# Two pairs of batches as two chains half a layer apart, in a four-layer attention and mixture-of-experts kernel

## Chip, cores and metric

The kernel runs on one core of one Trainium2 chip. The metric is the device time of one launch in microseconds (us); lower is better.

## What is computed

The input x has 4 batches of 512 tokens of 128 channels, the context 4 x 32 tokens. Four layers follow, each an attention over the context and a feed-forward part, both added to x, both on a layer-normalised x:

```
x = x + L0_xattn(ln(x), ctx)      # 16 heads of 8, mask
x = x + L0_ffn(ln(x))             # 8 experts, top 2, gelu, 128 -> 512 -> 128
x = x + L1_xattn(ln(x), ctx)      # one head, biases
x = x + L1_ffn(ln(x))             # 8 experts, top 2, relu, 128 -> 256 -> 128, biases
x = x + L2_xattn(ln(x), ctx)      # 16 heads of 64, a query sees every 128th key: one number per head for
                                  # the first 32 queries of a batch, the mean of the values for the others
x = x + L2_ffn(ln(x))             # 8-bit activations, ternary weights, depthwise conv of 3 taps, silu
x = x + L3_xattn(ln(x), ctx)      # 16 heads of 8, mask, biases
x = x + L3_ffn(ln(x))             # 8 experts, top 2, silu(g) * u, 128 -> 2 x 512 -> 128
```

## The kernel before

x stays in SBUF as 16 tiles of 128 tokens (X), 4 tiles a batch. A half is 8 tiles, two batches. Every engine has a program of its own, written in the order in which it runs, and waits on semaphores; nothing reorders them.

- **Attention of layers 0 and 3** (attention): a pipeline over 16 tiles. PE makes the scores (L1502 and a mask matmul), DVE takes the maximum and subtracts (L877, L878), ACT takes the exponential (L617), PE transposes (L1522), multiplies with the values (L1533), DVE normalises (L895, L896), PE transposes and projects (L1545, L1554), DVE adds to X (L884) and takes the statistics for the next normalisation (L888).
- **Layer normalisation** (ln_stats, ln_aggregate, ln_rstd, ln_scale): all on DVE; the reciprocal root is a chain of 12 small dependent operations (L791 to L799) for all the tiles of a call; the result goes to XNR (L804), which PE transposes (L1488) and ACT copies to XT (L605).
- **Router** (router, logits, ranks), once for each half: 8 logit matmuls, a chain of some 40 small DVE operations, with rank matmuls between, that gives each token's two slots (slot_i, L962), the expert of each slot tile (eid_i, L969), and the gates.
- **Experts** (experts): POOL scatters the 16 tiles-by-choice of a half by 16 indirect DMAs (L539) to DRAM, sorted by expert, in 23 slot tiles a half, 46 a layer. For each slot tile t, SP loads it (L383), PE transposes it (L1600), multiplies it with the expert's up-projection (L1612), which POOL has copied to a ring of 4 (wcur, L571), ACT applies the function (L647), PE multiplies down (L1626), ACT copies (L655), SP stores (L389). PE's order is: transpose t + 3, up t + 2, down t. POOL scatters half 1 between the weight copies of tiles 3 to 18 and gathers half 0 back (L553, 16 indirect DMAs) between those of tiles 30 to 45. The programs are loops over 4 slot tiles (Fori), POOL's is written out.
- **Combine** (combine): DVE adds the gathered rows times the gates to X (L1002), first all first choices of a half, then all second choices.
- **Layer 1's attention** (attention1_scores, attention1_softmax, attention1_values) runs for one half at a time, **layer 2's** (setup2, masked_result, xattn2) for all four batches at once, the conv part (quantise_x, ffn2) over 16 tiles in pairs.

All tiles of a stage are done before the next stage but for the two halves of the router. A stage between experts begins when POOL has gathered half 1: `gather(1, 0, MOVES)` stands behind the last weight copy, and takes 16 DMAs in a row.

Of the kernel before, what the change touches and what calls it, by code (L numbers as in the profile page):

```python
# [8 lines left out]
I32 = mybir.dt.int32  # L9
# [24 lines left out]
SLOTS = GROUPS * NT  # L34
RING = 4
STEPS = SLOTS - 3
MOVES = TOPK * GT
LAG = 2 * RING
ROUNDS = STEPS // RING
# [11 lines left out]
RSQRT_SEED = float(0x5F3759DF)  # L51
assert GT == E == 2 * PAD

# [6 lines left out]
def turn_of(n, q):  # L60

    return B * n + q if n not in (2, 3) else 2 * B + q // GB * 2 * GB + (n - 2) * GB + q % GB


# [5 lines left out]
]  # L70


def build(nc, p0, p1, p3, cols, rows, bias, x, mask0, mask3, fc0, pj0, fc1, pj1, fc3, pj3,
          wkv, wq2, wout2, w1t, w2t, cw, out):
    ctx = ExitStack()
    with ctx:
# [69 lines left out]

        with nc.sbuf_tensor("bias_rows", [P, E * D], BF16) as bias_rows:
            pass
# [23 lines left out]
        l1_max = sb("l1_max", [P, TILES], F32)  # L172
        l1_sum = sb("l1_sum", [P, TILES], F32)
# [11 lines left out]
        slot_i = sb("slot_i", [P, TOPK, TILES], I32)  # L185

# [3 lines left out]

# [18 lines left out]

        with ExitStack() as l2_tiles:  # L210
            def l2x(name, shape, dt=F32):
                return l2_tiles.enter_context(nc.sbuf_tensor(name, shape, dt))

            wkv_s = l2x("wkv_s", [P, 2 * INNER])
            wq_s = l2x("wq_s", [P, INNER])
            wout_s = l2x("wout_s", [P, IC, D])
            kall = l2x("kall", [P, INNER])
            vall = l2x("vall", [P, INNER])
# [3 lines left out]
        WC = sb("WC", [P, E, 640], F32)  # L222

        wmean = sb("wmean", [P, 2, 4], F32)
        xrow = [sb(f"xrow{i}", [P, D], F32) for i in range(RING)]

        with ExitStack() as attention_tiles:
            def at(name, shape, dt):
                return attention_tiles.enter_context(nc.sbuf_tensor(name, shape, dt))

            rrow = at("rrow", [B, HK], F32)
            with nc.sbuf_tensor("rparts", [B, PARTS, HK], BF16) as rparts:
                pass
            XT = at("XT", [P, TILES, P], F32)

            with ExitStack() as routing_tiles:
                lg, second, cand, oh1, oh2, dl, place, pick = (
                    routing_tiles.enter_context(nc.sbuf_tensor(n, [P, GT, E], F32))
                    for n in ("lg", "second", "cand", "oh1", "oh2", "dl", "place", "pick"))
                le = routing_tiles.enter_context(nc.sbuf_tensor("le", [1, NT, E], F32))  # L240
            PR = at("PR", [P, 2, HK], F32)
            with nc.sbuf_tensor("PT1", [K, TILES, P], F32) as PT1:
                pass
            PT = at("PT", [P, 2, HC, P], F32)

        with ExitStack() as ffn_tiles:
            def ff(name, shape, dt):
                return ffn_tiles.enter_context(nc.sbuf_tensor(name, shape, dt))

            XQ = ff("XQ", [P, TILES, D], F32)
            xqh = ff("xqh", [P, 2, S + 2], F32R)
            xql = ff("xql", [P, 2, S + 2], F32R)
            zqT = ff("zqT", [P, 2, F2C, P], BF16)
# [3 lines left out]
        gb = [sb(f"gb{i}", [P, 4, P], F32) for i in range(2)]  # L259
        wcur = sb("wcur", [P, RING, 1024], F32)  # L260


        with nc.sbuf_tensor("kbd", [P, B, H, K], F32) as kbd:
            pass
        YG = [sb("YG0", [P, GT, D], F32)]
        Y = sb("Y", [P, RING, D], F32)

        kbd_rest = sb("kbd_rest", [P, B * H * K - (GT + RING) * D], F32)
        YG.append(sb("YG1", [P, GT, D], F32))
# [37 lines left out]
        gathered = [[sem(f"gathered{g}{k}") for k in range(TOPK)] for g in range(GROUPS)]  # L307
        x_loaded = [sem(f"x_loaded{i}") for i in range(RING)]
        ex_t, ex_xc, ex_w, ex_up, ex_act, ex_dn, ex_y = (
            sem(n) for n in ("ex_t", "ex_xc", "ex_w", "ex_up", "ex_act", "ex_dn", "ex_y"))  # L310
# [7 lines left out]
        x2_n, x2_t, x2_xl, x2_q, x2_m, x2_e, x2_o, x2_ot, x2_otc, x2_y, x2_yc, x2_mm, x2_added = (  # L318
            sem(n) for n in ("x2_n", "x2_t", "x2_xl", "x2_q", "x2_m", "x2_e", "x2_o", "x2_ot", "x2_otc", "x2_y", "x2_yc",
                             "x2_mm", "x2_added"))  # L320
        fs_sum, fs_mm, fs_ready = (sem(n) for n in ("fs_sum", "fs_mm", "fs_ready"))
# [3 lines left out]
        ex_mul = sem("ex_mul")  # L325
        experts_known = sem("experts_known")
        bias_split, bias_out, rows_out, in_key_rows, sel_ready, fs_read, fs_taps = (
            sem(n) for n in ("bias_split", "bias_out", "rows_out", "in_key_rows", "sel_ready", "fs_read", "fs_taps"))
        combined = sem("combined")
        mfill_clear, bias_clear, cb_clear = (sem(n) for n in ("mfill_clear", "bias_clear", "cb_clear"))  # L330
# [3 lines left out]
        UP1, DOWN1 = WC[:, :, 0:384], WC[:, :, 384:640]  # L334
        bias1 = UP1[:, :, 256:384].bitcast(BF16)
# [12 lines left out]
        def _(sp):  # L348
# [29 lines left out]
            def experts(layer):  # L378
# [19 lines left out]
                def half_of(t):  # L398
                    return t // NT
# [1348 lines left out]
```

## Time and profile before

| what | us |
|---|---|
| median of 3 runs (745.79 to 748.82) | 748.1 |
| the profiled execution, whole | 745.98 |
| its span, first to last instruction | 744.2 |
| PE / DVE / POOL / ACT busy | 550.2 / 357.0 / 306.4 / 239.9 |
| mean granted TensorE clock | 0.821 |

All rows of a trace are from the profiled execution; its time is 1.8 us more than its span. Busy time is the sum over an engine's instructions; overlapping ones are counted once. An arrow `out<-in` names what an instruction writes and reads. Of the clock, 1.00 is 2.4 GHz and 0.50 is 1.2 GHz.

### The profile page before, as it was taken

Reading aid. Unit: us, or ns where it says so; the run is one execution under the profiler, and the core shown is the slowest. Engines: PE = TensorE matmul, PEld = TensorE weight load, DVE = VectorE, ACT = ScalarE, POOL = GpSimd, SP = SyncE. Lnnn points to the kernel's source line nnn. Section 1 sums busy time; section 2 is a strip of 40 time slices with the busy share of each in tenths; the row PEclk is TensorE's granted clock in tenths of the full one; section 3 lists DMA queues with packets and bytes.
Section 4 is the critical chain, followed back from the end, with each engine's and each line's share of the span. In section 5 each row is a group of like instructions: output and inputs, shape, how many; then the busy total and the mean of one; then the engine's idle time right before and its main releaser. Section 6 shows DMA issues by size and latency. Waiting matters only on the chain.

```text
span 744.2 us, 13194 instructions
## 1 busy us (share of the span) xinstructions
PE 550.2 (74%) x3830; PEld 470.0 (63%) x3845; DVE 357.0 (48%) x1306; ACT 239.9 (32%) x615; POOL 306.4 (41%) x415
## 2 busy tenths in 40 slices
PE   4998539999854547999854099769960699999930
PEld 2676419999833537898423077547850699999930
DVE  6888840001439663002459958777786122222232
ACT  1453105555411103565200033335410233433310
POOL 6000177648370356867620000000007876467534
PEclk9999558999955557999966589979955799999975
DMA  9940013323220012443100340030001222122222
GB/s 283 300 134 2 7 52 101 97 70 104 80 66 7 20 52 74 125 120 107 32 25 1 109 131 1 1 113 1 1 1 46 61 75 65 45 63 67 58 67 63
DMA packets 74485, 52.65 MB, mean 71 GB/s; under 512 B 9339, under 2 KB 67620, under 8 KB 74285
## 3 DMA queue, kind: packets, MB, share of 16 engines
q1 hardware_dynamic: 68301, 39.58, 18.2%
q0 software_dynamic: 6144, 12.60, 5.7%
q8 instruction: 18, 0.29, 0.2%
q14 instruction: 22, 0.18, 0.1%
HBM read 32.71 MB, written 19.43 MB: 70 GB/s over the span
## 4 chain that ended last, share of the span: by engine, by line
PE 62%; DVE 19%; POOL 8%; issue 5%; DMA 3%; ACT 1%; POOLq 1%; another core or an unknown queue 0%; SPq 0%; DVEq 0%; ACTq 0%
PE bank L1612 21%; PE bank L1626 14%; PE bank L1445 5%; PE bank L1502 4%; PE bank L1533 4%; POOL xs L539 4%; PE bank L1600 2%; POOL YG L553 2%; POOL XNR L553 2%; PE bank L1522 2%; DVE XNR L804 2%; PE bank L1488 1%; DVE stats L780 1%; DVE mv L786 1%; PE bank L1343 1%
## 5 line engine op out<-in xcount | busy, mean ns | idle before, releaser
L539 POOL DMA_INDIRECT xs<-XNR,slot_i x96 | 93.9, 978 | 255.7 <-DVE slot_i L962 234.1
L1612 PE MATMUL bank<-xT,wcur 128*128 128x128 f32 x1288 | 178.0, 283 | 1.1 <-issue 0.2
L1612 PEld LDWEIGHTS bank<-xT,wcur 128*128 128x128 f32 x1288 | 162.8, 196 | 5.0 <-issue 2.7
L987 DVE TENSOR_TENSOR hT<-gb,bank 128x512 f32<-128x512 f32 x46 | 31.6, 687 | 107.7 <-ACT gb L647 107.7
L1002 DVE SCALAR_TENSOR_TENSOR X<-XNR,gates,X 128x128 f32<-128x128 f32 x48 | 14.7, 377 | 135.6 <-DMA XNR<-ys,slot_i 135.6
L571 POOL COPY wcur<-WA 128x512 f32 x92 | 56.1, 611 | 19.4 <-PE bank L1612 17.9
L553 POOL DMA_INDIRECT XNR<-ys,slot_i x48 | 47.0, 979 | 34.5 <-DMA ys<-Y 22.8
L647 ACT ACTIVATE hT<-bank 128x512 f32<-128x512 f32 (+1 forms) x92 | 45.1, 490 | 40.2 <-PE bank L1612 22.1
L1600 PE MATMUL bank<-ident,xrow 128*128 128x128 f32 x138 | 39.6, 288 | 24.9 <-DMA xrow<-xs 20.5
L553 POOL DMA_INDIRECT YG<-ys,slot_i x48 | 48.4, 1009 | 11.1 <-issue 10.8
L655 ACT ACTIVATE Y<-bank 128x128 f32<-128x128 f32 x138 | 38.2, 277 | 42.3 <-PE bank L1626 31.4
L642 ACT ACTIVATE xT<-bank 128x128 f32<-128x128 f32 x138 | 37.6, 273 | 40.4 <-PE bank L1600 38.5
L1626 PE MATMUL bank<-WA,hT 128*128 x368 | 48.3, 275 | 0.0
L1626 PE MATMUL bank<-WB,hT 128*128 x368 | 48.3, 275 | 0.0
L647 ACT ACTIVATE gb<-bank 128x512 f32<-128x512 f32 x46 | 27.5, 597 | 63.8 <-PE bank L1612 63.8
L1626 PEld LDWEIGHTS bank<-WA,hT 128*128 128x128 f32 x368 | 44.6, 192 | 0.0
L1626 PEld LDWEIGHTS bank<-WB,hT 128*128 128x128 f32 x368 | 44.6, 192 | 0.0
L1488 PE MATMUL bank<-ident,XNR 128*128 128x128 f32 x96 | 25.7, 441 | 22.5 <-DVE XNR L804 22.5
L571 POOL COPY wcur<-WB 128x512 f32 x46 | 28.1, 611 | 32.8 <-PE bank L1612 32.6
L605 ACT ACTIVATE XT<-bank 128x512 f32<-128x512 f32 x24 | 14.3, 597 | 72.5 <-PE bank L1488 72.5
L1600 PEld LDWEIGHTS bank<-ident,xrow 128*128 128x128 f32 x138 | 20.1, 147 | 27.3 <-issue 25.6
L1488 PEld LDWEIGHTS bank<-ident,XNR 128*128 128x128 f32 x96 | 17.5, 189 | 30.8 <-DVE XNR L804 23.7
(311 smaller groups left out, 1043.5 us busy)
## 6 DMA issues: line engine op xcount, KB each, us to landing
xrow<-xs SPq DMA_DIRECT2D x138, 64.0 KB
ys<-Y SPq DMA_DIRECT2D x138, 64.0 KB
WA<-in_fc_dram SPq DMA_DIRECT2D x16, 256.0 KB, 4.7
xs<-zeros SPq DMA_DIRECT2D x2, 1472.0 KB, 10.6
WA<-in_pj_dram SPq DMA_DIRECT2D x8, 256.0 KB, 6.0
WB<-in_fc_dram SPq DMA_DIRECT2D x8, 256.0 KB, 4.7
WB<-in_pj_dram SPq DMA_DIRECT2D x8, 256.0 KB, 6.2
xs<-XNR,slot_i POOLq DMA_INDIRECT x96, 2.3
```

The lines of the kernel that those rows point to most:

```text
L539: pool.indirect_dma_start(out=xs_dram[g], out_offset=bass.IndirectOffsetOnAxis(ap=slot_i[:, k, t:t + 1], axis=0), in_=XNR[:, t, :], in_off ...
L553: pool.indirect_dma_start(out=halves[k][:, j, :], out_offset=None, in_=ys_dram[g], in_offset=bass.IndirectOffsetOnAxis(ap=slot_i[:, k, t:t ...
L571: ins = pool.tensor_copy(wcur[:, t % RING, k * width:(k + 1) * width], w[:, bass.ds(e, 1), :].rearrange("p a f -> p (a f)"))
L642: act.activation(xT[s][:, :], bank[4 + s][:, 0:P], ACT.Copy).then_inc(ex_xc, 1)
L647: act.activation(dst[:, 0:nc_f, :], bank[s % 2][:, 0:f].rearrange("p (c t) -> p c t", c=nc_f), L["act"]).then_inc(ex_act, 1)
L655: act.activation(Y[:, s, :], bank[6 + s % 2][:, 0:D], ACT.Copy).then_inc(ex_y, 1)
L987: dve.tensor_tensor(hT[s][:, :, :], gb[s % 2][:, :, :], bank[2 + s % 2][:, :].rearrange("p (c t) -> p c t", c=4), ALU.mult).then_inc(ex_mu ...
L1445: pe.matmul(dst, v[:, b % 2, at + j:at + j + P], w[:, j, :], start=(j == 0 and k == 0), stop=False)
L1488: ins = pe.transpose(bank[4 + q][:, j * P:(j + 1) * P], XNR[:, q * BT + j, :], ident[:, :])
L1600: pe.transpose(bank[4 + s4 % 2][:, 0:P], xrow[s4][:, :], ident[:, :]).then_inc(ex_t, 1)
L1612: ins = pe.matmul(dst, wcur[:, s4, at:at + P], xT[s4 % 2][:, :], start=True, stop=not L["bias"])
L1626: ins = pe.matmul(y, hT[s4][:, c, :], dn[:, bass.ds(e, 1), c * P:(c + 1) * P].rearrange("p a d -> p (a d)"), start=(c == 0), stop=(c == nc ...
```

## The change

The two halves become two chains. Each engine's program is written out, and a stage calls `beside(step)` in each of its steps, where pieces of the other half's small stages are put by tables:

```diff
+ROUTE00 = {0: 0, 1: 1, 2: 2, 3: 2, 4: 3, 5: 4, 6: 5}
+ROUTE01 = {1: 3, 2: 4, 3: 5, 5: 10}
+SETUP1 = {0: 1, 1: 6}
+ATTEND0 = {1: NT + 12, 2: NT + 13, 3: NT + 15, 4: NT + 17, 5: NT + 18}
+ROUTE11 = {1: 4, 2: 5, 3: 6, 5: 11}
+SETUP3 = {0: 15, 1: 18, 2: 19, 3: 20, 4: 20, 5: 20}
+CONV = {1: 20, 4: 23, 5: 25, 6: 27}
+SECOND0 = {1: 37, 2: 38, 3: 42}
+BACK2_AT = [1, 2, 2, 3, 3, 4, 4, 5]
+SECOND1_AT, QUANT1_AT = 1, 8
+ROUTE20 = {0: 0, 1: 1, 2: 1, 3: 1, 4: 2, 5: 3, 6: 4}
+ROUTE21 = {0: 0, 1: 2, 2: 3, 3: 4, 4: 5, 5: 7, 6: 8}
+SCATTER0 = {t: 2 for t in range(17, 25)}
+GATHER0 = {**{t: 2 for t in range(30, 34)}, **{t: 1 for t in range(34, 42)}}
+SCATTER1 = {NT - 1: MOVES}
+GATHER1 = {**{t: 2 for t in (30, 31)}, **{t: 1 for t in range(32, 44)}}
+SCATTER2 = {t: 2 for t in range(14, 22)}
+GATHER2 = {t: 1 for t in range(NT + 5, NT + 5 + MOVES)}
```

A table maps a piece to the step beside which it stands, or (SCATTER, GATHER) a step to the number of moves behind its weight copy. PE's program is:

```diff
-            attention(0, 0)
-            router(0, 1, gate0)
-            setup1()
...
-            experts(0, [UP0], DOWN0)
-            taps()
...
-            attention1_scores(2, 0)
-            attention1_values(0)
-            logits(3, 0, gate1)
...
+            attention(0, 0, 0, beside_attention00)
+            attention(0, 1, 0, beside_attention01)
...
+            experts(0, [UP0], DOWN0, beside_experts0)
+            attend(1, 1)
+            attend(1, 2)
+            setup2(0)
+            attend(1, 4)
+            attend(1, 5)
+            setup2(1)
+            for i in (1, 2, 3, 5):
+                route(1, 0, i)
+            masked_result()
+            for b in batches_of(1):
+                for i in (1, 2, 4, 5):
+                    attend(b, i)
...
+            experts(1, [UP1], DOWN1, beside_experts1)
+            second_attention(0, 5)
+            ffn2(0, lambda p: None)
+            transposes(4, 0)
...
+            attention(1, 0, 4, beside_attention10)
...
+            ffn2(1, beside_ffn1)
+            transposes(4, GB)
...
+            attention(1, 1, 4, beside_attention11)
...
+            experts(2, [GATE3, UP3], DOWN3, beside_experts2)
```

What stands beside what: the router of half 0 beside the attention of half 1 in layer 0, and beside the conv part of half 1 before layer 3's experts; the router of half 1 beside the first steps of each experts stage; layer 1's attention of batch 0 in steps 35 to 41 of experts 0, the other batches one after the other between experts 0 and 1; layer 3's key and value matrices and the conv weights beside experts 1; half 1's return from experts 1 beside the conv part of half 0; half 1's second attention (layer 2's) and its quantisation beside layer 3's attention of half 0.

The experts stage, written out, keeps PE's order and calls beside(t) ahead of it. The weight ring holds 8 copies of 512 columns (4 for layer 3), x is transposed through one PSUM bank instead of two, and stores run 6 tiles behind loads instead of 8:

```diff
+                for t in range(SLOTS):
+                    beside(t)
+                    if t + 3 < SLOTS:
+                        tr_x(t + 3)
+                    if t + 2 < SLOTS:
+                        up_mm(t + 2)
+                    dn_mm(t)
...
+                for t in range(SLOTS):
+                    if t % NT == 0:
+                        sp.wait_ge(scattered[t // NT], 16 * MOVES * (layer + 1))
...
+                for t in range(SLOTS):
+                    copy_weights(layer, ups, t)
+                    for i, (plan, move, g) in enumerate(((scatter_at, scatter, 1), (gather_at, gather, 0))):
+                        if t in plan:
...
+                            move(layer, g, first, moved[i])
```

The wait for the expert numbers is now made for each half. A gather waits also for the combine before it, brings both choices of a tile one after the other, and the combine goes tile by tile:

```diff
+            def back(layer, g, i):
+                j = BACK[layer][i]
+                t = g * GT + j
+                dve.wait_ge(gathered[g][j], 16 * TOPK * (layer + 1))
+                link(dve.scalar_tensor_tensor(out=X[:, t, :], in0=XNR[:, t, :], scalar=gates[:, 0, t:t + 1],
+                                              in1=X[:, t, :], op0=ALU.mult, op1=ALU.add))
...
+                ins = dve.scalar_tensor_tensor(out=X[:, t, :], in0=YG[:, j, :], scalar=gates[:, 1, t:t + 1],
+                                               in1=X[:, t, :], op0=ALU.mult, op1=ALU.add)
```

Each attention stage (setup aside) is called for a half at a time, 14 steps for 8 tiles, and so is the conv part. Side pieces share PSUM banks 2, 3 and 5, so a transposed batch waits for the copy of the one before it. The normalisation of layer 1's attention is made for each batch, that of the conv part's input for each batch, of a half's first tiles, and of each batch behind it. Loads that had their place between stages are issued at the start (layer 1's weights, layer 2's attention weights, mask3), and the tiles PT1, rrow, XQ and mask3_i share the places of others. What is computed is the same.

## Rows read from the trace of the kernel before

**Rows 1.** The page, part 1: busy us (share of the span) xinstructions.

```profile
PE 550.2 (74%) x3830; PEld 470.0 (63%) x3845; DVE 357.0 (48%) x1306; ACT 239.9 (32%) x615; POOL 306.4 (41%) x415
```

**Rows 2.** Busy time by stretch: length, engines, clock, DMA share, GB/s.

```profile
24.00:69.00 45.00, 43.22 (x280) 32.70 (x283) 34.99 (x92) 22.05 (x48) 0.53 (x1) 1.00 0.49 140
69.00:113.00 44.00, 19.79 (x84) 14.37 (x84) 29.50 (x156) 3.50 (x10) 18.91 (x21) 0.53 0.09 29
113.00:202.00 89.00, 88.70 (x781) 88.39 (x781) 8.99 (x44) 50.07 (x139) 56.56 (x74) 0.98 0.31 88
202.00:283.00 81.00, 39.14 (x158) 31.47 (x158) 52.96 (x232) 10.02 (x20) 30.98 (x33) 0.52 0.13 38
283.00:352.00 69.00, 67.36 (x554) 61.53 (x554) 6.22 (x19) 38.86 (x137) 54.61 (x78) 0.95 0.39 113
352.00:432.00 80.00, 37.97 (x134) 20.83 (x134) 56.14 (x214) 9.89 (x20) 17.52 (x16) 0.71 0.19 57
432.00:495.00 63.00, 53.62 (x310) 39.58 (x315) 47.28 (x154) 23.73 (x41) 0.00 (x0) 0.88 0.18 53
495.00:583.00 88.00, 56.31 (x352) 44.17 (x354) 63.59 (x242) 25.36 (x56) 18.75 (x22) 0.77 0.05 14
583.00:714.00 131.00, 130.54 (x1150) 129.92 (x1150) 33.35 (x53) 50.32 (x139) 81.58 (x119) 0.98 0.21 61
```

**Rows 3.** The chain, 86 to 114: start, length, what.

```profile
88.92 1.16 POOL xs L539
...
108.19 2.27 DMA xs<-XNR,slot_i
...
110.88 1.92 DMA xrow<-xs
```

**Rows 4.** Timeline of DVE, 200 to 284: start, length, instruction.

```profile
266.05 0.17 DVE L791 TENSOR_SCALAR var_eps<-mv 128x8 f32<-128x8 f32 x1
...
268.47 2.16 DVE L804 TENSOR_SCALAR XNR<-X,mv,rstd 128x128 f32<-128x128 f32 x8
274.42 0.23 DVE L919 TENSOR_TENSOR lg<-bank,br_all 128x64 f32<-128x64 f32 x1 [3.79 <-PE bank L1565]
...
281.89 0.17 DVE L962 CAST slot_i<-slot_f 128x16 int32<-128x16 f32 x1
```

**Rows 5.** Timeline of all engines, 60 to 69.

```profile
63.02 0.69 DVE L877 TENSOR_REDUCE smax<-bank 128x16 f32<-128x512 f32 x1 [0.44 <-PE bank L1504]
...
68.63 0.28 DVE L888 BATCH_NORM_STATS2 stats<-X 128x6 f32<-128x128 f32 x1
```

**Rows 6.** Timeline of POOL, 112 to 130.

```profile
116.16 0.99 POOL L539 DMA_INDIRECT xs<-XNR,slot_i  x1 [0.16 <-issue]
117.14 0.62 POOL L571 COPY wcur<-WA 128x512 f32 x1
```

**Rows 7.** Timeline of ACT, 112 to 119.

```profile
113.65 1.28 ACT L647 ACT_TABLE_LOAD   x1
115.26 0.60 ACT L647 ACTIVATE hT<-bank 128x512 f32<-128x512 f32 x1 [0.32 <-PE bank L1612]
```

**Rows 8.** Timeline of DVE, 352 to 440.

```profile
403.27 2.42 DVE L780 BATCH_NORM_STATS2 stats<-X 128x6 f32<-128x128 f32 x12
...
419.70 0.67 DVE L1130 TENSOR_TENSOR X<-X,bank 32x512 f32<-32x512 f32 x1
```

**Rows 9.** Timeline of DVE, 459 to 470.

```profile
465.84 1.22 DVE L1176 TENSOR_REDUCE zmax<-Z 128x2 f32<-128x1024 f32 x1 [0.36 <-ACT Z L721]
...
469.43 0.48 DVE L1200 BATCH_NORM_STATS2 stats<-X 128x6 f32<-128x128 f32 x2
```

**Rows 10.** Timeline of all engines, 702 to 745.

```profile
738.43 2.19 DVE L1002 SCALAR_TENSOR_TENSOR X<-YG,gates,X 128x128 f32<-128x128 f32 x8 [7.86 <-DMA YG<-ys,slot_i]
```

**Rows 11.** Timeline of all engines, 368 to 372.

```profile
368.90 1.76 DVE L1160 TENSOR_TENSOR w1c_l<-Z,w1c_h 128x1536 fp32r<-128x1536 f32 x1
...
369.29 2.19 POOL L553 DMA_INDIRECT YG<-ys,slot_i  x1 [0.30 <-issue]
```

More of the change, by code:

```diff
@@ L222, in build @@
         WC = sb("WC", [P, E, 640], F32)
+        bias_rows = sb("bias_rows", [P, E * D], BF16)
         wmean = sb("wmean", [P, 2, 4], F32)
[L225 to L244, printed above, removed]
@@ new lines, in setup, with attention @@
+            def setup(i, part=None):
+                banks = (1, 2) if i == 0 else (SIDE2, SIDE3)
+                for b in range(B):
+                    if part is None or part == b + 1:
+                        act.wait_ge(setup_mm, i * (B + 2) + 2 + b)
+                        act.activation(M[:, b, :], bank[banks[b % 2]][:, :], ACT.Copy).then_inc(m_evac, 1)
+            def attention(a, g, beside):
+                base = (a * GROUPS + g) * GT
+                for s in range(ALONG):
+                    beside(s)
+                    if s < GT:
+                        act.wait_ge(s_sub, base + s + 1)
@@ L635, in experts @@
+            def experts(layer, beside):
                 L = MOE[layer]
@@ new lines, in _ @@
+            values(1)
+            query_bias_rows()
+            for s in range(2, 6 + TAPS):
+                conv_weights(s)
+            back(1, 0, 0)
+            back(1, 0, 1)
+            second_attention(0, 0)
+            for b in batches_of(0):
+                add_masked(b * BT)
+            second_attention(0, 2)
+            second_attention(0, 4)
+            for i in range(2, GT):
+                back(1, 0, i)
+                add_masked(BACK[1][i])
+            quantise_x(0, 1, BT - 1)
@@ new lines, in _, with beside_attention11, beside_experts2 @@
+            ffn2(1, beside_ffn1)
+            def beside_attention11(s):
+                if s == 0:
+                    last_turn(1)
+            attention(1, 1, beside_attention11)
+            def beside_experts2(t):
+                for i in pieces(ROUTE21, t):
+                    route(2, 1, i)
+                for i in range(GT):
+                    if t == BACK3_AT[i]:
+                        back(2, 0, i)
+            products(beside_experts2)
+            for i in range(GT):
+                back(2, 1, i)
@@ L1497, in scores, with transposes, attention @@
+            def transposes(n, q):
+                dst = bank[4 + q] if (n, q) in ((0, 0), (0, 1)) else bank[SIDE]
+                for j in range(BT):
+                    pe.wait_ge(xn_ready, TURN[n, q] * BT + j + 1)
+                    ins = pe.transpose(dst[:, j * P:(j + 1) * P], XNR[:, q * BT + j, :], ident[:, :])
+                ins.then_inc(xt_mm, 1)
+            def attention(a, g, n, beside):
+                base, first = (a * GROUPS + g) * GT, g * GT
                 def scores(s):
-                    b = s // BT
@@ L1511, in attention @@
                 scores(0)
-                for s in range(TILES + 5):
+                for s in range(ALONG):
+                    beside(s)
                     j = s - 1
@@ L1585, in experts @@
+            def experts(layer, up, dn, beside):
                 L = MOE[layer]
```

1697 lines of the change are left out of this document (883 added, 814 removed).

## The prediction

> **What bounds the kernel now.** I read the busy line first [rows 1]: PE is busy 550.2 us of 744.2, DVE 357.0, so no engine fills the span. The cut by stage says more [rows 2]. In the three expert stages (113 to 202, 283 to 352, 583 to 714, together 289 us) PE is busy 98 to 100% at a clock of 0.95 to 0.98: whatever is put beside them and needs PE makes them longer. In layer 0's attention (24 to 69) PE is busy 43.2 us of 45, DVE 35.0. In the small stages (69 to 113, 202 to 283, 352 to 432) PE is busy half the time or less, mostly near 0.5 (1.2 GHz), while DVE is busy 29.5 of 44, 53.0 of 81 and 56.1 of 80 us. The chain ends them with the moves of tokens [rows 3]: 16 scatters start from 88.92 on, the last is landing from 108.19 for 2.27 us, and a tile is read back from 110.88 on in 1.92: PE starts 24 us after the first scatter. DVE's short dependent steps and POOL's moves are what could be hidden.
>
> **Prices.** The rsqrt chain of a normalisation takes 2.4 us, from 266.05 to 268.47, and is not shorter for fewer tiles; a router half takes 7.6 us from 274.42 to its slots at 282.06 [rows 4], with norm, scaling, expert numbers and gates some 15.5. By the calls of ln_rstd the old program has 12 such chains, the new one 24: 12 x 2.4 = 29 us more on DVE. An attention run ends 5.8 us after the reduce of its last tile at 63.02 [rows 5]; split in two it pays this tail twice, and 8 tiles cost 7 x 2.6 + 5.8 = 24 us.
>
> **A, start to first expert tile (112.9 now).** DVE normalises half 0 ahead of the keys, so the key matrices come 3.5 us later, but the 16-tile normalisation ahead of the transposes is gone: the first score stays near 24. The first run takes 24 + 5 (half 1's normalisation is 7 us of DVE, 2 fall in its idle time) and ends at 53. The second has half 0's router on DVE, which idles 10 us of 45 [rows 2], little of it in one piece: 24 + 15.5 ends at 92, with the slots known at 76. 25 us of scatter, landing and read give the first tile at 101.5: **-11**.
>
> **B, experts 0 (89 now).** Beside them go layer 1's setup, half 1's router and batch 0's attention. The stage 202 to 283 holds 39 us of PE at 0.52, some 20 at full clock; the parts moved here are 8.5. Half 1's logits stand in PE's queue at step 5, its ranks at step 10, which begins at 3.8 + 10 x 1.9 + 6 = 29 us, so its slots come at +32. POOL then has 16 scatters (0.98 each and 0.3 apart) with 7 weight copies between them (0.61 + 0.17) [rows 6]: 25 us, and 5 until tile 23 is read: +62. PE asks for it in step 20, at +48, and the step's two projections are queued behind that transpose. Stall: 14 (at least 5, if slots come at the time DVE has the ranks' inputs; 20, if DVE is late). The copies run 8 ahead and stay just ahead of PE meanwhile. ACT must alternate Gelu and Exp: a load takes 1.28 us, the next activation starts 1.6 us after it began [rows 7]. I count 16 loads against six now, 13 us of ACT; here two pairs, 0.5 us on the path. **+23.** The Trainium skill, "ScalarE: Activation LUTs", section "What ACT_TABLE_LOAD costs", puts a switch at about 2.66 us, a drain included. By it ten more switches would take 27 us of ACT. The trace shows the load alone.
>
> **C, between experts 0 and 1 (81 now).** PE keeps three batches of attention, router half 0, and gains the keys and values of layer 2, moved up. All engines run them in one written order: batch 1 16 us, those matmuls and the mean 10 at half clock, norm and router half 0 20, four returned tiles and batch 2 17, the same for batch 3, 17: 80. If the clock stays at full, as while these matmuls run back to back at 352, it is 69. POOL's 32 moves (40 us; the scatter waits for the slots) end before. I take 75: **-6**.
>
> **D, experts 1 (69 now).** Beside them: router half 1, keys and values of layer 3, conv weights, the first part of half 0's second attention. Half 1's slots at +25; 16 scatters in one go, queued behind weight copy 22, and the read: tile 23 at +51. PE, with 3 us of router and 10 of setups ahead of step 20, asks at +48. Then 26 steps of 1.3 less the short last ones, 32, and 5 for taps and queries: 88. **+19.** (+12 if DVE's pieces never hold PE, +26 if tile 23 comes 7 later.)
>
> **E, to the first conv matmul (80 now).** Half 0 is gathered by then; half 1's gather, 20 us, runs beside its conv block. DVE is left with six returned tiles, 6, their quantisation, 12 (12 tiles took 16.5 from 403.27 [rows 8]; half of the data, and a second rsqrt chain), that of the first tiles, 5.5, then transpose, copy, subtract, 3.5, after a start at +2: 29. **-50.5.**
>
> **F, conv, attention, conv, attention (152 now, 431.7 to 583.4).** The sum of DVE: conv pairs 8 x 4.7 (from the reduce at 465.84 to 469.9, and two adds [rows 9]) = 38, half 1's returned tiles 10, four norms 15, 16 attention tiles x 2.4 = 38, half 1's second attention 12, its quantisation 17.5, router half 0 15.5: 146 us almost without a gap, and 26 of pipeline heads and tails (four of 5 to 7, and PE's 7 us leg of second attention, where ACT copies stand ahead of the next exponential). 172: **+20** (+5 if it fits DVE's idle time, +35 if the legs add up). Half 0's scatter is hidden by the last attention.
>
> **G, experts 2 (131 now).** Half 1's router 3 on PE; DVE pieces of up to 5.4 us between products, hidden by a ring of two but for 2; a pair of loads 1; scatters two a tile, done about step 20, 1; the clock already up, -2: **+5**. **H, the end.** After the last gather there are two operations for one tile, not eight in 2.19 [rows 10]: **-1.5**.
>
> Sum: -11 + 23 - 6 + 19 - 50.5 + 20 + 5 - 1.5 = -2.0. The profiled execution took 745.98 and becomes 744.0. It lies 2.1 under the median of 748.1; on that scale the forecast is 746.1. The gaps are traded for longer full stages. About 0.5% (3.7 us) is what a measurement of this kernel tells from no change.
>
> **Contention.** While DVE ran 1.76 us with two SBUF inputs, a gather took 2.19 us, not 0.95 [rows 11]; moves and copies beside small DVE steps kept theirs within 0.05. I take 0, and for some ten large operations 1.2 each as the other end, 12. The Trainium skill, "SBUF — State Buffer", section "Who interferes with whom", says that GpSimd and DVE share one pair of ports, locked by one of them for a whole instruction. The trace agrees for this gather.
>
> **Rivals.** *The side work fits.* DVE idles 24 us in 495 to 583 and 16 in 432 to 495 [rows 2]. If its pieces fall there, F grows by 5, and if B's stall is 5: 746 - 15 - 9 = **722**. For it: attention is paced by PE. Against: my list is longer than the idle time. Chance 0.25.
> *In-order waits (slower).* A PE piece that waits for DVE or ACT stops every matmul behind it. Some 14 such pieces lie in full stages (steps 35 to 41 of experts 0, 37 and 38 of experts 1, the conv pairs), each with one tile of slack, 1.3 to 2.8 us; the case decides once DVE enters them over a tile late. At 1.4 us each +19: **765**. For it: DVE's queue carries 29 us more. Against: DVE is busy only 9 of 89 us in experts 0 now. 0.22.
> *Code supply.* The loops go; if PE waited 2 us for code (as long as the read-back of [rows 3]) 27 times over, **800**. Against: the attention, unrolled already, has PE busy 43.2 of 45. 0.05.
> *The sum as it stands*, 734 to 758: 0.48.
>
> **Numbers.** Faster by over 0.5% (under 744.4): 0.25, and 0.21 of the sum's case, 0.46. Within: 0.14. Slower: 0.13 of it, 0.22 and 0.05, 0.40. The range, 716 to 770, takes the fitting case with 6 below it and the waiting one with 5 above; left out are the code case and the tails of both.
>
> **What would show it.** Right: the first expert tile near 101; PE idle 10 to 18 us on a read of xrow in the middle of experts 0; experts 1 near 88 us; the first conv matmul 15 to 25 us before 431.7; DVE busy near 390 and nearly without a gap from there to the third experts; these starting near 582; 16 table loads. Wrong: no idle time at tile 23; conv and attention at PE's own pace; PE waiting for instructions.

## The result: 5.4% slower, and the profile after

The changed kernel takes 787.9 us (median of 9 runs, 783.2 to 790.1) against 746.7 (10 runs): a ratio of 1.054, 95% interval 1.052 to 1.057. The forecast of 746.1 and its range, up to 770, are missed. The profiled execution took 789.59, its span is 787.9, 43.7 over that of [rows 1].

The busy line of the page of after, and some of the costliest groups of DVE of the same trace (busy us and mean ns of one, then idle time before them):

```profile
PE 580.8 (74%) x3859; PEld 485.9 (62%) x3874; DVE 429.5 (55%) x1499; ACT 252.0 (32%) x632; POOL 306.2 (39%) x417
```

```profile
L883 DVE TENSOR_SCALAR XNR<-X,mv,rstd 128x128 f32<-128x128 f32 x100 | 34.2, 444 | 0.6
L878 DVE SCALAR_TENSOR_TENSOR rstd<-minus_half_vyy,seed_bits 128x8 f32<-128x8 f32 (+3 forms) x24 | 7.7, 319 | 0.8
L941 DVE COPY VB<-chunk_mask 128x16 f32<-128x16 f32 x8 | 4.4, 899 | 0.0
```

DVE has 72.5 us more than in [rows 1]; the forecast said 33 (390). There are 24 seeds of rsqrt chains, as counted. But a scaling takes 444 ns on average and a 16-column copy 899; the same forms, as often, took 340 and 160 in the trace before. With each instruction's own time added up, the chains have 34.7 us more, and the scalings and the small steps that write the value tiles (VB) some 20: the part that the forecast had at 0.

The windows of after, cut where the stages change (columns as in [rows 2]):

```profile
0.00:28.00 28.00, 9.78 (x28) 5.20 (x29) 17.81 (x56) 4.76 (x7) 13.88 (x40) 1.00 0.99 291
28.00:58.00 30.00, 24.38 (x150) 17.56 (x151) 23.75 (x81) 12.11 (x26) 0.00 (x0) 1.00 0.66 181
58.00:112.00 54.00, 39.41 (x170) 27.66 (x171) 37.62 (x138) 12.39 (x28) 19.17 (x23) 0.69 0.08 24
112.00:229.00 117.00, 102.58 (x857) 98.92 (x856) 37.98 (x135) 57.51 (x150) 56.01 (x73) 0.92 0.24 68
229.00:312.00 83.00, 44.31 (x152) 29.70 (x152) 40.38 (x176) 12.00 (x24) 34.66 (x41) 0.56 0.12 37
312.00:402.00 90.00, 84.67 (x626) 70.47 (x626) 51.14 (x154) 42.88 (x146) 51.58 (x70) 0.93 0.31 87
402.00:433.00 31.00, 8.33 (x40) 6.52 (x38) 25.99 (x112) 2.29 (x5) 15.36 (x16) 0.57 0.14 42
433.00:621.00 188.00, 133.42 (x669) 97.09 (x678) 136.52 (x497) 54.40 (x102) 20.28 (x24) 0.76 0.13 41
621.00:758.00 137.00, 133.89 (x1177) 132.74 (x1176) 52.64 (x138) 53.68 (x145) 80.06 (x116) 0.99 0.21 58
758.00:788.00 30.00, 0.00 (x0) 0.00 (x0) 5.65 (x16) 0.00 (x0) 15.24 (x16) 0.55 0.25 72
```

Against the steps of the forecast, with stages cut at the start of ACT's first copy of an expert input and of its last copy of an expert output, and at the first conv matmul:

| step | before | after | change | forecast | missed by |
|---|---|---|---|---|---|
| A start to first expert tile | 112.8 | 112.2 | -0.6 | -11 | +10.4 |
| B experts 0 | 89.0 | 116.6 | +27.6 | +23 | +4.6 |
| C between | 82.0 | 82.9 | +0.9 | -6 | +6.9 |
| D experts 1 | 68.3 | 90.6 | +22.3 | +19 | +3.3 |
| E to first conv matmul | 79.6 | 30.5 | -49.1 | -50.5 | +1.4 |
| F conv and attention | 151.7 | 188.3 | +36.6 | +20 | +16.6 |
| G experts 2 | 130.3 | 136.5 | +6.2 | +5 | +1.2 |
| H end | 30.5 | 30.3 | -0.2 | -1.5 | +1.3 |
| sum | 744.2 | 787.9 | +43.7 | -2.0 | +45.7 |

Three quarters of the miss is in A, C and F, stages in which PE isn't full.

**A.** DVE and POOL of after:

```profile
10.25 7.00 DVE L883 TENSOR_SCALAR XNR<-X,mv,rstd 128x128 f32<-128x128 f32 x8
...
9.72 1.79 POOL L597 MEMSET KV<- 3x2048 f32 x1
...
11.61 1.79 POOL L599 MEMSET score_rows<- 128x2048 bf16 x1
13.55 2.36 POOL L601 TENSOR_SCALAR_AFFINE_SELECT score_rows<-score_rows 128x2048 bf16<-128x2048 bf16 x1
```

Eight scalings last 7.0 us, to 17.25; POOL's last fill beside them ends at 15.91. Elsewhere eight take 2.1. The first reduce comes at 28.65, not at 24.3 as in the old trace. In the second attention run DVE waits 7.9 us in one piece for the router's logits, whose 16 matmuls take PE 3.6 us at half clock (0.50 from 64.9 to 85.4):

```profile
74.51 0.22 DVE L1002 COPY lg<-bank 128x64 f32<-128x64 f32 x1 [7.86 <-PE bank L1721]
...
70.89 3.58 PE L1721 MATMUL bank<-w,XT 128*128 128x8 f32 x16 [0.69 <-ACT XT L625]
```

**C.** What DVE waits for, and why ACT is late (after):

```profile
234.18 0.29 DVE L1111 TENSOR_TENSOR PR<-PR,l_max 128x128 f32<-128x128 f32 x1
242.57 0.28 DVE L1114 TENSOR_REDUCE l_sum<-PR 128x4 f32<-128x128 f32 x1 [8.10 <-ACT PR L668]
...
237.11 1.09 ACT L734 ACTIVATE KV<-bank 128x512 f32<-128x512 f32 x2 [5.33 <-PE bank L1502]
239.83 1.08 ACT L734 ACTIVATE KV<-bank 128x512 f32<-128x512 f32 x2 [1.64 <-PE bank L1502]
240.94 1.28 ACT L668 ACT_TABLE_LOAD   x1
242.23 0.31 ACT L668 ACTIVATE PR<-PR 128x128 f32<-128x128 f32 x1
...
233.31 6.48 PE L1502 MATMUL bank<-wkv_s,w 128*128 128x512 f32 x8
```

The exponential of batch 1 has its input at 234.5 and runs at 242.2: two pairs of copies, which wait for PE's key and value matmuls, stand ahead of it in ACT's written order. The granted clock of the stage is 0.56.

**B.** The wait at tile 23 is there, as forecast, 11.0 us long:

```profile
168.80 0.97 POOL L547 DMA_INDIRECT xs<-XNR,slot_i  x1 [0.31 <-issue]
...
172.86 0.48 PE L1750 MATMUL bank<-ident,xrow 128*128 128x128 f32 x1 [11.03 <-DMA xrow<-xs]
```

### The profile page after: what moved, and what is told of

The parts are those of the page before. It is cut to its first block, busy times and chain, and to the rows that moved or that the text cites. A ratio compares the mean times of both kernels' runs of the same rounds, so it can differ in the third digit from the quotient of the medians.

```text
span 787.9 us, 12370 instructions
## 1 busy us (share of the span) xinstructions
PE 580.8 (74%) x3859; PEld 485.9 (62%) x3874; DVE 429.5 (55%) x1499; ACT 252.0 (32%) x632; POOL 306.2 (39%) x417
## 4 chain that ended last, share of the span: by engine, by line
PE 53%; DVE 27%; issue 6%; POOL 6%; ACT 3%; DMA 3%; POOLq 1%; another core or an unknown queue 0%; DVEq 0%; ACTq 0%
PE bank L1762 15%; PE bank L1777 10%; POOL xs L547 3%; PE bank L1687 3%; PE bank L1601 3%; DVE XNR L883 2%; PE bank L1657 2%; PE bank L1750 2%; DVE stats L860 2%; PE bank L1678 2%; PE bank L1721 2%; DVE y_squared L876 1%; DVE minus_half_vyy L877 1%; DVE rstd L878 1%; PE bank L1645 1%
## 5 line engine op out<-in xcount | busy, mean ns | idle before, releaser
L1762 PEld LDWEIGHTS bank<-xT,wcur 128*128 128x128 f32 x1288 | 166.0, 199 | 2.6 <-ACT xT L699 1.5
L1074 DVE SCALAR_TENSOR_TENSOR X<-XNR,gates,X 128x128 f32<-128x128 f32 x48 | 18.4, 383 | 63.5 <-DMA YG<-ys,slot_i 62.7
L561 POOL DMA_INDIRECT YG<-ys,slot_i x48 | 46.5, 970 | 13.2 <-issue 12.6
L1777 PE MATMUL bank<-WA,hT 128*128 x368 | 49.1, 278 | 0.0
L1657 PE MATMUL bank<-M,XT 128*128 128x512 f32 x64 | 45.7, 805 | 3.0 <-ACT XT L625 2.3
L641 ACT ACTIVATE PR<-PR 128x512 f32<-128x512 f32 x32 | 20.1, 629 | 80.6 <-DVE PR L953 80.4
L1687 PEld LDWEIGHTS bank<-VB,PT 128*128 128x128 f32 x256 | 38.2, 228 | 2.4 <-issue 1.8
L1687 PE MATMUL bank<-VB,PT 128*128 128x36 f32 x256 | 38.7, 303 | 1.2 <-DVE ON L969 1.2
```

The lines of the kernel that those rows point to most:

```text
L561: pool.indirect_dma_start(out=(XNR[:, t, :], YG[:, j, :])[k], out_offset=None, in_=ys_dram[g], in_offset=bass.IndirectOffsetOnAxis(ap=slot ...
L1657: pe.matmul(bank[s % 2][:, :], XT[:, t, :], M[:, b, :], start=True, stop=False)
L1687: ins = pe.matmul(bank[4][:, c * VW:(c + 1) * VW], PT[:, j % 2, c, :], VB[:, b, c, :], start=True, stop=True)
L1762: ins = pe.matmul(dst, w[:, c * P:(c + 1) * P], xT[t % 2][:, :], start=True, stop=not L["bias"])
L1777: ins = pe.matmul(y, hT[t % RING][:, c, :], dn[:, bass.ds(e, 1), c * P:(c + 1) * P].rearrange("p a d -> p (a d)"), start=(c == 0), stop=(c ...
```

## Experiments

Two theories. **Volume**: DVE's added work (chains, and operations stretched beside POOL) lies on the path nearly whole. **Legs**: pieces queued in written order make engines wait for each other, and PE, short of work, runs at half clock. Each kernel is timed beside the kernel before; medians of before in the four groups are 748.0, 748.2, 747.5 and 747.5. The changed kernel itself was timed only beside the 746.7 above, so a difference against its 787.9 is uncertain by about 1 us on top of the scatter of the runs. Stage lengths are those of the profiles, one execution each, and they scatter too: among profiles in which nothing ahead of it was edited, A is 109.9 to 112.5 long, and among those in which F was not edited, F is 184.0 to 188.9.

**1. Clears held back.**

```diff
+            pool.wait_ge(mrow_ready, 1)
             pool.memset(KV[0:PARTS, :], 0.0).then_inc(kv_clear, 1)
```

> The changed kernel, with GpSimd's last clears and its masked fill (12 us of them lay beside the first normalisation) held back until DVE has written the mask row. Ports theory: the eight scalings of half 0 took 6.7 us instead of the 2.1 they take elsewhere because GpSimd worked beside them; alone they end 4.5 us earlier, the first score reduce comes near 24.2 instead of 28.65, and as every stage after it hangs on the one before, the whole time falls by 4.4 to about 783.5. Rival (the scalings are slow for another reason, or the gain is eaten by a later load): the first reduce stays near 28.6 and the time within 1 us of 787.9.

```profile
10.26 2.14 DVE L884 TENSOR_SCALAR XNR<-X,mv,rstd 128x128 f32<-128x128 f32 x8
24.56 0.68 DVE L953 TENSOR_REDUCE smax<-bank 128x16 f32<-128x512 f32 x1
```

The scalings take 2.14, the reduce comes at 24.56, the first expert tile at 107.2, 5 us earlier than in the changed kernel and 2.7 earlier than in any other profile without an edit in A. The fill, held back, now lies beside a small copy of DVE (20.84, 2.03 us instead of 0.16), which may take part of the gain back. The timed runs (787.6, ratio 1.053, 1.047 to 1.058) scatter over 8 us and don't show a gain of that size. That the fills stretch the scalings is shown, a gain in time isn't by this experiment.

**2. Ranks of half 1 earlier.**

```diff
-ROUTE01 = {1: 3, 2: 4, 3: 5, 5: 10}
+ROUTE01 = {1: 3, 2: 4, 3: 5, 5: 7}
-SCATTER0 = {t: 2 for t in range(17, 25)}
+SCATTER0 = {t: 2 for t in range(14, 22)}
```

> The changed kernel, with half 1's rank matmuls in step 7 of experts 0 instead of step 10 and its scatters from step 14 instead of 17. DVE had the ranks' inputs at 133.4, PE ran them at 141.7. Both theories: slots some 6 us earlier, the wait of 11.0 us at tile 23 shrinks to 3 to 5. Stall alone counts: 787.9 falls to 780 to 782. Stall and clock (the granted clock was at half for 13.7 us after the stall, from 175.0 to 188.6, which at full clock would be 7 us less): if the shorter stall leaves the clock up, 774 to 777. Rival (another late thing stands behind it, such as the gather of half 0): under 2 us gained.

785.7 (1.049, 1.045 to 1.053). PE's wait at tile 23 fell from 11.03 to 3.39 us, tile 23 came 6.1 earlier, experts 0 took 113.0 instead of 116.6. Half of what the wait lost came back, and the total misses both expected values; its interval touches that of the changed kernel (1.052 to 1.057). In the profile PE is idle 6.3 us less in experts 0 (7.3 instead of 13.6) but busy 2.7 us more: the granted clock is at half for only 3.4 us at the wait (13.6 before, from 163.9 to 177.5; the 175.0 to 188.6 above is 11.1 us too late), and again for 6.8, from 200.6 to 207.4, beside batch 0's attention, where it was at its upper level before.

**3 and 4. One refinement step, in the changed kernel and in the old one.**

```diff
-                for k in range(3):
+                for k in range(1):
```

> The changed kernel, with one refinement step in each reciprocal square root instead of three (normalised values lose accuracy, the amount of other work is the same). It takes 24 x 6 small steps of 0.2 us off DVE, 29 us, as much as the twelve added chains put on. Volume theory (DVE's added work is what lengthens the kernel, all of it on the path): 787.9 falls by 27 to 31, to about 759. Legs theory (only chains that a waiting PE stands behind count; some 15 of 24, at the head of the first attention, the attentions of layer 1, the quantisations, the heads of the later attentions): it falls by 15 to 20, to about 770, and PE's waits on DVE in the conv and attention block stay near 25 us. If DVE is never the bound: under 5.

> The kernel before, with one refinement step in each reciprocal square root instead of three (its values lose accuracy): 12 x 6 small steps of 0.2 us, 14.5 us less of DVE. In the changed kernel the same edit took 29 us off DVE and 26 off the time. Volume theory: here too nearly all of it is on the path, 748.0 falls by 11 to 14, to 734 to 737, and the difference between the kernels falls from 40 to 25 to 28 us: the twelve added chains are worth 12 to 14 of the 40. If the old kernel hides its chains (rival): it falls by under 6, and the added chains are worth 20 or more.

761.6 (1.017, 1.014 to 1.020) and 735.9 (0.984, 0.982 to 0.987). 28.8 us of small steps, pauses between them included, gave 26 back in the changed kernel, 14.4 gave 12 in the old one. So two of the three steps of the twelve added chains cost 14 us; a whole chain is 2.4 us, twice as much, and at the same rate the added chains are worth some 28 of the 40 us (an estimate). The stretch of conv and attention, in the changed kernel with one step:

```profile
417.00:596.00 179.00, 133.52 (x672) 96.95 (x682) 127.97 (x443) 54.63 (x102) 22.33 (x27) 0.77 0.15 44
```

DVE is busy 128.0 of 179 us, after 136.5 of 188: 9 less work, 9 less time, and in both 51 us in which DVE waits. Volume, for this stage.

**5 and 6. Relu for Gelu and Silu, in both kernels.**

```diff
-    dict(up=512, f=512, act=ACT.Gelu, bias=False),
+    dict(up=512, f=512, act=ACT.Relu, bias=False),
```

(and the same for Silu in experts 2 and the conv block)

> The changed kernel, with Relu in place of Gelu and Silu in experts 0, experts 2 and the conv block (their values are other ones, the amount of work is the same). In the trace Relu follows an exponential without a load, so 16 loads of function tables become one or two. Tables on the path (rival of the volume theory): 14 x 1.28 = 18 us less, 770. Tables mostly beside waiting (mine: only those at the head of a stage count, five or six of them): 6 to 8 us less, 780 to 782. Hidden altogether: within 2 us of 787.9.

> The kernel before, with Relu in place of Gelu and Silu (its values are other ones): five of its six loads of function tables go. The same edit took 8.6 us off the changed kernel, which had 16 loads. If a load costs its 1.28 us or less wherever it stands: 748.0 falls by 2 to 6, and the ten added loads are worth 3 to 7 of the 40 us. Rival (what Relu saves in the changed kernel is not the loads but the activations themselves, which the old kernel has too): it falls by 8 to 9.

779.3 (1.042, 1.040 to 1.043), against 747.7 in the old kernel (1.000, 0.999 to 1.001). Five loads of the old kernel cost nothing. Without fifteen of its loads the changed one is 8.6 faster, and by the stages 7.5 of that is C (82.9 to 75.4), which held a single load, the one of 240.94 above. So the cost doesn't go by the number of loads. It isn't shown to be that one load either: it takes 1.28 us, DVE's wait for the exponential fell by 2.7 (8.10 to 5.44), and the clock of the stage was 0.64, not 0.56. In this run the clock was back at its upper level at 234.0, still during the key and value matmuls and 3 us before the exponential; in the changed kernel it was at half from 232.1 to 239.0. What made it rise sooner is open.

**7. Router of half 0 behind the attention.**

```diff
-            attention(0, 1, beside_attention01)
+            attention(0, 1, lambda s: None)
+            for i in ROUTE00:
+                route(0, 0, i)
```

(on DVE, PE and ACT)

> The changed kernel, with half 0's router behind layer 0's second attention instead of inside it. Inside, attention and router took 47 us from 58.5 to 105.8, at a clock that was at half for 20 us, and the slots were known 29 us after its start. If overlap works as meant: attention alone takes 24 and the router 18, with its 16 logits matmuls, so the slots come at 58.5 + 26 + 18 = 102, 15 later, and the total is 800 to 803. Legs theory: PE's queue made the overlapped pair almost as long as the two in a row (47 against 44), so the first expert tile comes 10 to 13 later, but half 1's normalisation and router start earlier and take out some of the wait at tile 23: total 792 to 796. If nothing was gained by the overlap: within 2 us of 787.9.

807.1 (1.076, 1.071 to 1.081), 19.2 more: more than any of the three expected. This overlap works, and the legs theory falls for this place.

**8. Scatters of half 1 spread in experts 1.**

```diff
-SCATTER1 = {NT - 1: MOVES}
+SCATTER1 = {t: 2 for t in range(NT - 1, NT + 7)}
```

> The changed kernel, with half 1's scatters in experts 1 two to a weight copy instead of 16 in one go. In one go they end at 357.2 and seven copies follow back to back, in which DVE's five small steps for the values took 2.8 to 3.3 us instead of 0.2. Ports theory: those steps fall back to under 0.8 each, PE's wait of 4.3 us for them goes or halves, and DVE's busy time in the stage falls by 3 to 6 us. The scatters end 4 to 5 us later, so tile 23 is later by as much; total between 2 less and 3 more than 787.9. Rival (the steps were slow for another reason): they stay at 2 to 3 us.

In the changed kernel, ahead of the edit:

```profile
356.76 3.26 DVE L941 COPY VB<-chunk_mask 128x16 f32<-128x16 f32 x1
357.06 2.96 DVE L939 TENSOR_TENSOR VB<-bank,chunk_mask 128x128 f32<-128x128 f32 x1
357.26 2.78 DVE L941 COPY VB<-chunk_mask 128x16 f32<-128x16 f32 x1
...
357.25 3.19 POOL L578 COPY wcur<-WC 128x384 f32 x7
```

With it:

```profile
357.40 0.17 DVE L941 COPY VB<-chunk_mask 128x16 f32<-128x16 f32 x1
...
357.68 0.43 DVE L941 COPY VB<-chunk_mask 128x16 f32<-128x16 f32 x1
...
358.22 0.22 DVE L941 COPY VB<-chunk_mask 128x16 f32<-128x16 f32 x1
```

The stretching goes with the run of copies. The total is 793.0 (1.061, 1.058 to 1.063), 5 more and above the expected range: the stage is 94.4 long instead of 90.6. Tile 23 is 2.9 us later, with a wait of 4.5 us for it that the changed kernel didn't have, and that counts for more than DVE's 3 us.

**9. Batch 0's attention behind experts 0.**

```diff
-                for i in pieces(ATTEND0, t):
-                    attend(0, i)
...
+            for i in (1, 2, 4, 5):
+                attend(0, i)
```

> The changed kernel, with PE's and ACT's four pieces of batch 0's attention (layer 1) after experts 0 instead of in its steps 35 to 41. Overlap works as meant: experts 0 get shorter by no more than the pieces' own 3 us of PE and two table loads, the small stage behind grows by 14 to 16, total 798 to 800. Legs theory: each piece inside held PE for DVE or ACT in its queue, so experts 0 get shorter by 6 to 8 us, total 795 to 797. If putting them inside gained nothing at all: within 2 us of 787.9.

793.5 (1.062, 1.058 to 1.067). Experts 0 are 6.0 shorter (110.6), C is 11.6 longer (94.5): the first as the legs theory had it, the second less than either, so the total is below both. (F was 184.0 in this profile, 4 shorter though nothing in it was edited: that much a single profile can be off.) Inside experts 0 the pieces cost half of what they take out of C.

**10. Exponential first.** On ACT, between experts 0 and 1:

```diff
             attend(1, 1)
-            setup2(0)
             attend(1, 3)
+            setup2(0)
             attend(1, 4)
```

> The changed kernel, with one thing moved in ACT's order between experts 0 and 1: batch 1's exponential ahead of the copies of keys and values instead of behind them. In the trace DVE waits 8.1 us for that exponential (234.5 to 242.6), because ACT's first copy stands ahead of it and PE's key and value matmuls run 6.5 us at half clock. Legs theory (waits in written order add to the path): the exponential comes at 235, PE's transposes of the probabilities at 240 instead of 243.5, and the time falls by 3 to 4 us, to about 784. Volume theory (only DVE's work counts): within 1 us of 787.9.

```profile
232.50 0.29 DVE L1111 TENSOR_TENSOR PR<-PR,l_max 128x128 f32<-128x128 f32 x1
233.17 0.29 DVE L1114 TENSOR_REDUCE l_sum<-PR 128x4 f32<-128x128 f32 x1 [0.38 <-ACT PR L668]
```

```profile
227.00:299.00 72.00, 36.47 (x156) 25.01 (x154) 40.29 (x179) 11.80 (x23) 34.99 (x41) 0.65 0.15 43
```

777.0 (1.041, 1.038 to 1.044): 10.8 less, three times the expected. DVE's wait went from 8.10 to 0.38, its work stayed at 40.3, and C took 71.8 instead of 82.9. PE was busy 36.5 us instead of 44.3 with the same matmuls: the granted clock was at its upper level from 234.6 to 251.7. In the changed kernel it was at half for 24 of the 27 us from 232.1 to 259.4; it had risen at 239.0 and fell again at 242.4, when PE had been idle since 239.8, waiting for the exponential. Volume falls for this stage. Not all of the 11 us is the wait: the rise at 234.6 instead of 239.0 came during the key and value matmuls, ahead of anything that waits for the exponential. In experiment 11, with the same edit, the clock was at half for 6.8 us during these matmuls (220.6 to 227.4), as in the changed kernel, and C was 74.4: 8.5 less, about the wait alone.

**11. Three edits of order (1, 2, 10) with the full arithmetic, and 12. with one refinement step as well.**

> The changed kernel with its full arithmetic and three edits of order: the late clears, the earlier ranks of half 1, the exponential first. With one refinement step in addition they gave 743.8; three steps cost 26.3 in the changed kernel alone. If the edits add up with each other: 787.9 - 4 - 3.5 - 10.8 = 769.5, and 743.8 + 26.3 = 770.1. Some 22 us over the old kernel then stay, and they are the chains (14) and what conv and attention gained in legs (some 10). If the single step was what let the edits count (rival): 775 or more.

> The changed kernel with four edits at once: one refinement step, the late clears, the earlier ranks of half 1, the exponential first. If they add up: 787.9 - 26.3 - 4 - 3.5 - 3.5 = 750.5, still not faster than the old kernel's 748, and 15 slower than the old kernel with one refinement step (735.9). If they share what they save (the wait at tile 23 is longer once DVE is faster elsewhere): 755. Rival (the chains of half the size let the side work fit): under 742.

773.2 (1.035, 1.032 to 1.038) and 743.8 (0.993, 0.990 to 0.995). The first lies 3 to 4 above the sums expected and under the rival's 775. The second is 7 under the 750.5 expected, most of it because the exponential was worth 10.8 and not 3.5. Experiment 10 alone has 777.0, so the first two give 4 together (the intervals just touch). The three edits give 15 with the full arithmetic and 18 with one refinement step (761.6 to 743.8), so they add up within the scatter; with the full arithmetic 3.5% stay.

**13. The second attention of half 1 in one go.**

```diff
-                second_attention(1, s - SECOND1_AT)
+                if s == 0:
+                    for i in range(7):
+                        second_attention(1, i)
```

> The changed kernel, with the second attention of half 1 done in one go ahead of layer 3's first attention run instead of in its steps 1 to 7. Inside, first reduce to the next block's first maximum took 78 us (475.1 to 553), with 7.7 us in which DVE waits for PE's leg. Overlap works: the second attention alone has legs of some 30 us, of which 12 are DVE's, so serial costs 14 to 18 more, total 802 to 806. Legs theory (in order queues make both as long as in a row): within 5 us of 787.9.

800.2 (1.071, 1.069 to 1.074), 12.4 more, where 14 to 18 were expected: overlap saves most of what it should here.

**14 and 15. Two legs in F.** The last PE leg of the second attention cut in two, and the router ahead of experts 2 a step later from its logits on:

```diff
+                if s == 6:
                     pe.wait_ge(x2_otc, 2 * g + 2)
```

```diff
-ROUTE20 = {0: 0, 1: 1, 2: 1, 3: 1, 4: 2, 5: 3, 6: 4}
+ROUTE20 = {0: 0, 1: 1, 2: 1, 3: 2, 4: 3, 5: 4, 6: 5}
```

> The changed kernel, with the last PE leg of the second attention cut in two: the transposes of the heads stay in their step, the output projection, its copy and the transposes back come one step later on PE and ACT, the quantisation of the first tiles one step later on DVE. In the trace DVE waits 7.7 us there (506.7 to 514.4), since ACT's copy for the leg (511.09, asked for PE's 3.5 us of projections) stands ahead of an exponential whose input was ready at 506.3. Legs theory: of the 7.7 us 3 to 5 go, total 783 to 785. Volume theory (the wait moves to the next step): within 1.5 us of 787.9.

> The changed kernel, with the router of half 0 ahead of the last experts one step later from its logits on. In the trace both transposes and the logits, 3.5 us of PE and two copies, stand ahead of the conv matmuls of step 1, and DVE waits 5.0 us for the next maximum (558.8 to 563.8). Legs theory: with the logits in step 2 some 2 us of that wait go, total 785 to 787. Volume theory: within 1 us of 787.9. Against both: the slots come 5 us later, and if the scatter is then no longer hidden, the third experts wait and the total is 790.

The two waits in the changed kernel:

```profile
514.42 0.26 DVE L968 RECIPROCAL rsum<-bank 128x16 f32<-128x16 f32 x1 [7.72 <-PE bank L1687]
...
563.80 1.22 DVE L1256 TENSOR_REDUCE zmax<-Z 128x2 f32<-128x1024 f32 x1 [5.04 <-ACT Z L753]
```

and with the leg cut:

```profile
507.54 0.26 DVE L970 RECIPROCAL rsum<-bank 128x16 f32<-128x16 f32 x1 [2.16 <-PE bank L1690]
...
513.19 0.26 DVE L970 RECIPROCAL rsum<-bank 128x16 f32<-128x16 f32 x1 [2.68 <-PE bank L1690]
```

Cut leg: 790.6 (1.057, 1.052 to 1.061), no gain in time; of the 7.7 us of waiting 2.9 went, and F is 1.1 shorter, within its scatter. Router later: 784.1 (1.051, 1.045 to 1.057); in the profile F is 4 shorter and experts 2 wait for nothing new. Its interval overlaps that of the changed kernel, and F was as short in experiment 9, so the 3.8 aren't shown. The edit also takes away two table loads (14 instead of 16), since the router's exponential now comes behind the last Silu of the conv block; leg and loads can't be told apart here.

**16. All of it**, with one refinement step.

> The changed kernel with all edits so far that should help: one refinement step, the three mends, the split leg, the later router. 743.8 with the first four; by the legs theory 3 to 5 and 1 to 2 less: 737 to 740, level with the old kernel with one refinement step (735.9). By the volume theory no change from 743.8.

736.9 (0.985, 0.982 to 0.987), 6.9 less than without the cut leg and the later router (743.8; the intervals of the ratios don't overlap), and F fell from 178.5 to 173.0. So what neither showed alone is shown for both together, with one refinement step; legs and the two loads share it. The total is level with the old kernel with one step (735.9). Both beat both kernels of this study, at the price of less accurate normalisation; neither is ahead of the other.

## Why the prediction was wrong

The mechanisms it named are in the trace; the sum took the parts that fill gaps at their own length, and the gaps of the old kernel for free.

- **A, -11 taken, -0.6 came.** Step that failed: "the first score stays near 24". It came 4.4 later, with the scalings beside POOL's clears (the rows of A above); experiment 1 took 4.1 of it away. Next, "24 + 15.5 ends at 92, with the slots known at 76": the slots came at 87.2, 29 us after the attention's start instead of 23. The sum had no wait of DVE in it; the 7.9 us for the logits, with PE at half clock, is one, and as long as the miss. No run took it away, so that it is the cause is argued. The 25 us from the slots to the first tile came as forecast. The overlap still beats doing the two in a row (experiment 7).
- **B, +23 taken, +27.6 came.** The stall was 11, forecast 14. PE was busy 102.6 us against 88.7, and idle another 14: 4.6 over the forecast. With batch 0's attention out of its steps the stage is 6.0 shorter (experiment 9), of which PE's busy time is 3.6. The term 8.5 for the added parts was at full clock; the clock was at half for 13.6 us around the stall.
- **C, -6 taken, +0.9 came.** Step that failed: "All engines run them in one written order: batch 1 16 us, those matmuls and the mean 10". I added them as if ACT's order didn't matter. One exponential behind four copies made it 8.5 (experiment 11) to 11 (experiment 10) longer. With it moved C is 71.8 or 74.4: inside my own bounds of 69 and 80.
- **D and E** were right within 4 us: 90.6 for 88, 30.5 for 29. The gain that carried the change is real and is the size forecast, 49 us.
- **F, +20 taken, +36.6 came.** The sum of DVE (146) was not too small: DVE was busy 136.5. "26 of pipeline heads and tails" was: DVE waited 51 us. The warning stood in [rows 2]: in 432 to 583 the old kernel's DVE was busy 110.9 of 151, so 40 us of waiting were there already, with half as many heads. Old waiting (40), 11 more, and DVE's busy 136.5 make the 188 measured. That is an account of the time; that the old waiting stays whole and that the 11 come from the added heads no run shows by itself. Two legs cut together gave 5 to 7 us (16), less DVE work gave its full length (3).
- **G, H** right within 1.3.
- **Contention**, taken as 0 with 12 as its other end. Step that failed: "I take 0". On the path stood 4 us of it at the start; the 3 us in experts 1 could not be turned into time (experiment 8), and what the rest cost no run measures. DVE was stretched beside fills and weight copies, up to 3.9 us for a step of 0.17. The rule of the Trainium skill ("SBUF — State Buffer", "Who interferes with whom") that the shared ports are locked for a whole instruction was on record and was given no weight. The trace agrees that one engine holds the other up, but not with the length of one instruction: the 3.9 us span seven of POOL's copies of 0.6.
- **Tables.** The count of 16 was right. Without them the time is 8.6 less, 7.5 of it in C, where the forecast had none; outside C the profiles show no cost clear of their scatter, so the 0.5 us for a pair is neither shown nor refuted.
- **Code supply** is out: the unrolled experts 2 keep PE busy 133.9 of 137 us.
- **"DVE busy near 390"**: it was 429.5, with the stretching above in it. In F it was under the forecast all the same.

- **Rivals.** *The side work fits* (722) is out: in F it came on top of the old idle time. *In-order waits* (765) is nearest to what happened, shown for C and in part for B and F, but it was priced by the PE pieces in full stages alone; the dear one stood in a small stage, where ACT's and DVE's queues cross.

Undone, the causes are worth: the added chains some 28 us (estimate; the forecast had them in its sums), one exponential 8 to 11, the clears and the ranks 4, the two legs of F with two loads 7 (with one refinement step). E's gain of 49 is used up by B and D, which grow by 50. What stays open is how F's 51 us of waiting divide among its heads.

## What to carry to other kernels

When work is moved beside other work, start from the idle time that the stretch has in the old trace, with its causes, and add the moved work's own; don't fill the one with the other unless the row that ends each wait is gone. Write out every engine's queue around a moved piece: one activation behind copies it doesn't need was worth 8 to 11 us, as much as all fifteen table loads. And splitting a batch doubles the fixed chains: 2.4 us of small steps are as long for 8 tiles as for 16, and here nearly nine tenths of their length stood on the path.

## What the runs showed of the hardware

- POOL's copies back to back can keep a small DVE step out for most of their run. A DVE step of 0.17 us took 3.91 beside eight copies; it ended at 112.44, about with the start of the last one, and the next step (0.52) still beside that one:

```profile
107.64 0.17 DVE L876 TENSOR_TENSOR y_squared<-seed_bits 128x8 f32<-128x8 f32 x1
...
108.53 3.91 DVE L878 SCALAR_TENSOR_TENSOR rstd<-minus_half_vyy,seed_bits 128x8 f32<-128x8 f32 x1
...
108.48 4.49 POOL L578 COPY wcur<-WA 128x512 f32 x8
```

  In experts 1 two copies of 16 columns took 3.26 and 2.78 beside seven weight copies; with two scatters between the copies they took 0.16 to 0.43 (experiment 8).
- The same matmuls cost PE 36.5 us in C with the clock at its upper level for 17 us in a row, and 44.3 where it was up for two stretches of 3.4 us (experiment 10). It fell there at 242.4, when PE had stood idle for 2.6 us. 7.7 us less of waiting shortened C by 8.5 in one run and 11 in another.
- Loads of function tables took 1.28 us each. Five of them cost the old kernel nothing (ratio 0.999 to 1.001 without them), fifteen the changed one 8.6, most of it in one stage and more than the one load there takes.
- The changed kernel's runs spread over 7 us in 9, the old one's over 3 in 10; its shortest run (783.2) had a mean clock of 0.832, its longest (790.1) 0.823.
